# Filler products on TensorE in the routing stage of a graph and mixture-of-experts layer, with fewer rank 1 scatters between the groups and expert chunks aligned to the end of their lists

## The edit

It does three things. (1) `keep_clock` puts products of a matrix of ones by a matrix of zeros, 512 columns each, at nine places of TensorE's program: before the banks of the sum over neighbours are opened, behind that stage, at five places of the routing, and 20 of them between the chunk table and the first chunk. Their results are not read. (2) The number of rank 1 scatters behind the rank 0 scatters of a group falls from 2 to 1, and of those issued before the chunks from 15 to 13; so the last group has 9 rank 1 scatters behind its 5 of rank 0, where it had 7. (3) Null rows now lie ahead of each list, stored once early on; a chunk is aligned to the end of its list, so `store_pad` and its 16 stores behind the lists go, and the table's arithmetic is another.

```diff
-BETWEEN, EARLY = 2, 15
+BETWEEN, EARLY = 1, 13
-CAP = N + P + 3
+CAP = P + N + 3
...
+                lists = xs[r2 * RR:r2 * RR + NX * CAP, :].rearrange("(e n) d -> n e d", e=NX)
+                sp.dma_start(lists[0:P], null[:].rearrange("p (a d) -> p a d", a=1).to_broadcast([P, NX, ROW])
+                             ).then_inc(nulls_stored, 16)
...
-            sp.wait_ge(rows_known, 1)
-            for e in range(NX // 2):
-                store_pad(sp, 0, e)
             sp.wait_ge(table_done, 1)
-            sp.wait_ge(nulls_stored, 32)
-            sp.wait_ge(pads_stored[0], NX * 16)
+            sp.wait_ge(nulls_stored, 64)
             sp.wait_ge(sent[0], NT * 16)
             for c in range(NCH):
                 if c == MC:
-                    sp.wait_ge(pads_stored[1], NX * 16)
                     sp.wait_ge(sent[1], NT * 16)
                 load_chunk(c)
-                if XB <= c < XB + 2 * NX and c % 2 == 0:
-                    store_pad(sp, 1, (c - XB) // 2)
...
-            act.wait_ge(rows_known, 1)
-            for e in range(NX // 2, NX):
-                store_pad(act, 0, e)
...
+            chain(nc.vector.scalar_tensor_tensor(list_row[:, :, 0:NX], ends[:], -float(P), list_row[:, :, 0:NX],
+                                                 ALU.mult, ALU.add))
+            chain(nc.vector.tensor_tensor(to_next[:], list_row[:, :, 1:NX + 1], list_row[:, :, 0:NX], ALU.subtract))
...
+            def keep_clock(ps, n):
+                for _ in range(n):
+                    nc.tensor.matmul(ps[:], ones16[:], zeros[:], start=True, stop=True)
...
             pe.wait_ge(keys_done, 2)
+            keep_clock(spare, 6)
             for ps in agg:
                 zero(ps[:], True)
...
+            pe.wait_ge(adj_done, NBLK * NT)
+            keep_clock(m0, 8)
             pe.wait_ge(mix_added, NT)
             pe.wait_ge(h1_done, 4)
...
             graph3(0)
+            keep_clock(lg_ps, 7)
             graph3(1)
+            keep_clock(lg_ps, 14)
             transpose_tokens(0)
+            keep_clock(lg_ps, 4)
             logits(0)
             for g in range(G):
                 if g + 2 < G:
                     graph3(g + 2)
                 if g + 1 < G:
+                    pe.wait_ge(tkT_done, (g + 1) * 3)
+                    keep_clock(m0, 8)
                     transpose_tokens(g + 1)
                 positions(g)
                 if g + 1 < G:
+                    pe.wait_ge(lg_read, g + 1)
+                    keep_clock(lg_ps, 3)
                     logits(g + 1)
...
             pe.wait_ge(tkT_done, G * 3)
+            pe.wait_ge(table_done, 1)
+            keep_clock(m0, 20)
             turn_rows(0)
             turn_rows(1)
             first_layer(0)
```

More of the change, by code:

```diff
@@ L199, in build @@
         chunk_of = sb("chunk_of", [1, MC])
-        chunk_row = sb("chunk_row", [1, 2, MC])
+        chunk_row = sb("chunk_row", [1, MC])
+        list_row = sb("list_row", [1, 2, NX + 1])
+        to_next = sb("to_next", [1, 2, NX])
         stats = sb("stats", [TP, NT, 6])
@@ L254, in build @@
         row_of = sb("row_of", [1, 2 * MC], I32)
-        pad_of = sb("pad_of", [1, 2 * NX], I32)
         edges_in, z_in, gnn_in, q_in, kv_in, mix_in, ffn_in = map(sem, (
@@ L289, in build @@
             "t3_ready", "tkT_done", "lg_ready", "lg_read", "diff_done", "ex_done", "oh_done", "pos_ready", "pos_read"))
-        slot_done, cum_done, cnt_ready, rows_known, table_done = map(sem, (
-            "slot_done", "cum_done", "cnt_ready", "rows_known", "table_done"))
+        slot_done, cum_done, cnt_ready, table_done = map(sem, (
+            "slot_done", "cum_done", "cnt_ready", "table_done"))
         sent = [sem(f"sent{r2}") for r2 in range(2)]
-        pads_stored = [sem(f"pads_stored{r2}") for r2 in range(2)]
         xch_in = [sem(f"xch_in{s}") for s in range(XB)]
@@ L322, in block_out @@
             return agg[i % 3][half * H1:(half + 1) * H1, 0:4 * TP]
-        def store_pad(eng, r2, e):
-            at = eng.value_load(pad_of[0:1, r2 * NX + e:r2 * NX + e + 1], min_val=0, max_val=2 * RR - P)
-            eng.dma_start(xs[bass.ds(at, P), :], null[:]).then_inc(pads_stored[r2], 16)
         block = ctx.enter_context(nc.Block())
@@ L453, in set_tables @@
                                allow_small_or_imprecise_dtypes=True).then_inc(rows_set, 1)
-                nc.gpsimd.iota(base[:], [[RR, 2], [CAP, NX]], base=0, channel_multiplier=0,
+                nc.gpsimd.iota(base[:], [[RR, 2], [CAP, NX]], base=P, channel_multiplier=0,
                                allow_small_or_imprecise_dtypes=True)
@@ L459, in set_tables @@
                                allow_small_or_imprecise_dtypes=True)
-                nc.gpsimd.iota(chunk_row[:], [[RR, 2], [P, MC]], base=0, channel_multiplier=0,
+                nc.gpsimd.iota(list_row[:, :, NX], [[RR, 2]], base=NX * CAP + NULLS * P - MC * P, channel_multiplier=0,
+                               allow_small_or_imprecise_dtypes=True)
+                nc.gpsimd.iota(chunk_row[:], [[P, MC]], base=0, channel_multiplier=0,
                                allow_small_or_imprecise_dtypes=True).then_inc(rows_set, 1)
@@ L1071, in _ @@
             chain(nc.vector.tensor_copy(held_of[:], counts))
-            nc.vector.tensor_tensor(pad_of[:].rearrange("p (r x) -> p r x", r=2), held_of[:],
-                                    base[0:1, :].rearrange("p (r x) -> p r x", r=2), ALU.add).then_inc(rows_known, 1)
+            nc.vector.tensor_tensor(list_row[:, :, 0:NX], held_of[:], base[0:1, :].rearrange("p (r x) -> p r x", r=2),
+                                    ALU.add)
             chain(nc.vector.tensor_scalar(nch[:], held_of[:], 1.0 / P, (P - 1.0) / P - 0.5 + 0.25 / P, ALU.mult, ALU.add))
@@ L1086, in _ @@
             chain(nc.vector.tensor_reduce(expert_f[:], past[:], AX_X, ALU.add))
+            chain(nc.vector.scalar_tensor_tensor(list_row[:, :, 0:NX], ends[:], -float(P), list_row[:, :, 0:NX],
+                                                 ALU.mult, ALU.add))
+            chain(nc.vector.tensor_tensor(to_next[:], list_row[:, :, 1:NX + 1], list_row[:, :, 0:NX], ALU.subtract))
             for r2 in range(2):
                 last = nc.vector.tensor_tensor(past[:, r2, :, :], past[:, r2, :, :],
-                                               ends[:, r2:r2 + 1, :].to_broadcast([1, MC, NX]), ALU.mult)
+                                               to_next[:, r2:r2 + 1, :].to_broadcast([1, MC, NX]), ALU.mult)
             chain(last)
-            chain(nc.vector.tensor_reduce(prior[:], past[:], AX_X, ALU.max))
-            chain(nc.vector.scalar_tensor_tensor(first_row[:], prior[:], -float(P), chunk_row[:], ALU.mult, ALU.add))
-            chain(nc.vector.scalar_tensor_tensor(first_row[:], expert_f[:], float(CAP), first_row[:], ALU.mult, ALU.add))
+            chain(nc.vector.tensor_reduce(prior[:], past[:], AX_X, ALU.add))
+            for r2 in range(2):
+                last = nc.vector.scalar_tensor_tensor(first_row[:, r2, :], prior[:, r2, :], list_row[:, r2, 0:1],
+                                                      chunk_row[:], ALU.add, ALU.add)
+            chain(last)
             nc.vector.tensor_copy(row_of[:], first_row[:].rearrange("p r c -> p (r c)"))
```

## The program it belongs to

```python
xn = _layernorm(x)
x = x + gnn(xn, src, dst, w, W1, W2, W3) + mix(xn, Wq, Wkv, Wproj, bproj)
tokens = _layernorm(x)
logits = tokens @ router_w.T                   # 8 experts
rw, re = jax.lax.top_k(softmax(logits), 2)     # rank 0 and rank 1 of each token
rw = rw / rw.sum(-1, keepdims=True)
y = tokens
for e in range(8):
    h = gelu(tokens @ w1[e] + b1[e], approximate=False)
    y = y + combine[:, e:e+1] * (h @ w2[e] + b2[e])
x = x + y
```

## Where the time went without the edit

| what | value |
|---|---|
| time, median of 3 runs | 515.15 us (514.3 to 517.36) |
| the profiled execution | 517.46 us, span 515.7 us |
| TensorE (PE) busy | 441.4 us, 86% of the span |
| VectorE (DVE) busy | 325.9 us, 63% |
| ScalarE (ACT) busy | 271.6 us, 53% |
| GpSimd (POOL) busy | 235.1 us, 46% |
| granted TensorE clock over the span | 0.899 of full |

### One profiled run, no edit

How to read it: one execution, slowest core, us unless ns; L and a number is a source line. 1 busy time by engine, 2 the same in 40 slices (tenths; PEclk the granted TensorE clock), 3 DMA queues, 4 the chain that set the end, 5 groups by cost and what they waited for, 6 DMA issues and landing times.

```text
span 515.7 us, 10120 instructions
## 1 busy us (share of the span) xinstructions
PE 441.4 (86%) x3269; PEld 345.3 (67%) x3270; DVE 325.9 (63%) x878; ACT 271.6 (53%) x620; POOL 235.1 (46%) x258
## 2 busy tenths in 40 slices
PE   2999999978999999999996398740499999999992
PEld 1788887854666655666654287730498999999981
DVE  3676648754777767777741767762087888766661
ACT  1775554545777766777661458600244444444440
POOL 5035864443111111111210008788567764688884
PEclk9999999975999999999999665555599999999997
DMA  8705210936576655566673002335555543466752
GB/s 217 168 5 164 83 27 2 324 81 146 122 132 130 129 128 128 129 129 128 128 128 65 1 1 76 91 105 144 140 154 170 176 138 114 86 110 114 125 89 25
DMA packets 122450, 58.72 MB, mean 114 GB/s; under 512 B 95797, under 2 KB 119585, under 8 KB 122398
## 3 DMA queue, kind: packets, MB, share of 16 engines
q1 hardware_dynamic: 107262, 42.29, 35.1%
q0 software_dynamic: 13744, 14.39, 12.9%
q10 hardware_dynamic: 1392, 1.39, 1.1%
HBM read 19.14 MB, written 20.34 MB: 77 GB/s over the span
## 4 chain that ended last, share of the span: by engine, by line
PE 73%; DMA 8%; DVE 7%; ACT 5%; POOL 3%; issue 2%; SPq 1%; POOLq 0%; DVEq 0%; ACTq 0%
PE bank L1432 12%; PE bank L1245 11%; PE bank L1443 11%; PE bank L1234 9%; PE bank L1170 4%; DMA region_a<-region_a 4%; PE bank L1276 4%; PE bank L1180 3%; PE bank L1183 3%; PE bank L1421 3%; PE bank L1377 3%; POOL xs L544 2%; DMA rows<-in_x 2%; PE bank L1256 2%; PE bank L1192 2%
## 5 line engine op out<-in xcount | busy, mean ns | idle before, releaser
L628 ACT CAST region_a<-bank 128x500 bf16<-128x500 f32 (+1 forms) x175 | 112.0, 667 | 50.2 <-PE bank L1234 44.6
L544 POOL DMA_INDIRECT xs<-rows,slot_i x50 | 61.6, 1232 | 53.7 <-issue 49.7
L1245 PE MATMUL bank<-region_a,region_z 125*64 125x500 bf16 (+1 forms) x525 | 71.7, 369 | 3.1 <-DMA region_a<-region_a 3.1
L1234 PEld LDWEIGHTS bank<-region_a 128*128 128x128 bf16 x625 | 42.6, 104 | 47.4 <-issue 32.9
L1234 PE MATMUL bank<-region_a 128*128 128x125 bf16 x625 | 67.0, 227 | 4.7 <-ACT region_a L628 2.2
L518 POOL COPY wide<-den 125x256 f32<-125x256 f32 x25 | 11.4, 456 | 129.9 <-DVE den L930 129.9
L1432 PE MATMUL bank<-region_a,region_c 128*128 128x128 f32 x512 | 69.9, 280 | 0.7 <-ACT region_a L693 0.6
L1443 PE MATMUL bank<-region_c,region_a 128*128 128x256 f32 x256 | 66.2, 381 | 0.0
L1432 PEld LDWEIGHTS bank<-region_a,region_c 128*128 128x128 f32 x512 | 63.9, 196 | 1.5 <-ACT region_a L693 0.8
L562 POOL DMA_INDIRECT out<-region_a x32 | 55.9, 1747 | 11.5 <-issue 9.1
L1105 DVE COPY region_c<-region_w 128x1026 f32 x64 | 45.9, 717 | 22.0 <-issue 21.1
(11 more groups left out here) (215 smaller groups left out, 795.2 us busy)
## 6 DMA issues: line engine op xcount, KB each, us to landing
region_a<-xs SPq DMA_DIRECT2D x64, 130.5 KB
region_w<-in_w SPq DMA_DIRECT2D x4, 1024.0 KB, 9.7
rows<-in_x SPq DMA_DIRECT2D x5, 560.0 KB
xs<-null SPq DMA_DIRECT2D x2, 913.5 KB, 7.7
xs<-null SPq DMA_DIRECT2D x12, 130.5 KB, 4.8
ztab<-region_z SPq DMA_DIRECT2D x5, 234.4 KB
out<-region_a POOLq DMA_INDIRECT x64
xs<-rows,slot_i POOLq DMA_INDIRECT x50, 4.0
```

Of the source, the lines that this page charges most:

```text
L544: nc.gpsimd.indirect_dma_start(xs, bass.IndirectOffsetOnAxis(slot_i[:, t, r2:r2 + 1], 0), rows[:, t, :], None).then_inc(sent[r2], 16)
L628: nc.scalar.copy(to, chunk_ps[n % 2][:, 0:w * TP].rearrange("p (c t u) -> p c t u", c=w, t=NT)).then_inc(adj_done, 1)
L1234: last = nc.tensor.matmul(chunk_ps[n % 2][:, (c - lo) * TP:(c - lo + 1) * TP], loh[:, t % 2, c, :], koh[:, t % 2, c, 0:TP], start=True, st ...
L1245: last = nc.tensor.matmul(block_out(b), zparts[:, t, part, :], adjT[0:TP, t % 2, lo:hi, 0:TP], start=False, stop=False, skip_group_check=True)
```

## Expected

GpSimd's scatters, not TensorE, were taken to bound the kernel between routing and chunks, with TensorE busy from there to the end; 6.2 + 3 + 2 + 1.5 = 12.7 us saved gave 502.5 us, range 496 to 509.5.

## Timing with the edit

Faster: a run takes 1.4% less time than it did.

The changed kernel takes 508.02 us (median of 4 runs, 505.79 to 509.21) against 514.81 us before (514.3 to 517.36): a ratio of 0.9856, 95% interval 0.983 to 0.9883. The profiled execution took 508.36 us (span 506.4 us), 9.1 us less than the profiled one before, which was 2.6 us slower than its median; so what the traces add up to is more than the 6.8 us of the medians.

A forecast was written before the change was run, and what follows sets the result against it.

The forecast's parts named there:

- The scatters' order: Between routing and chunks: last rank 0 scatter 29th instead of 33rd, four places at 1.54 us, so first load 6.2 us earlier.
- The clock in routing: In routing: fillers keep the clock full, the first group's logits and transposes shorten, first scatter some 3 us earlier.
- The clock at the start of the sum over neighbours: At the start of that sum: fillers raise the clock from 0.57; about 4 us to win, 1.5 counted.
- The clock at the first chunks: At the first chunks: 6.49 us of TensorE work at clock 0.51 would be worth 3 us, 2 counted.
- The null stores: Null stores and table end before the last scatter lands, so their change is worth nothing on this path.
- The strongest way to slower: In routing: clock stays low despite fillers, which delay each group's positions past GpSimd's pace; end at about 523 us.

## Review

### Why the prediction was right in direction, and where it failed

The forecast was 502.5 us, in a range of 496 to 509.5; measured were 508.02 us against 514.81. The kernel is faster because the last scatter of rank 0 comes four places earlier (5.4 us less from the first scatter to the first chunk load) and because the filler products hold the clock in routing (3.1 us and more). It is less so than forecast mainly because the stores of null rows, now issued early, delay a gather in the first stage (3.8 us in the mean of the traces; 4.9 us by the time with these stores moved). That the null rows' change is worth nothing is the step that failed most. A second one failed as well: 2 us counted for the clock at the first chunks did not come.

- **The scatters' order: right.** The claim was that the chunk loads wait for the last scatter of rank 0, and that moving it from 33rd to 29th place saves 6.2 us. In the traces with two rank 1 scatters a group it is 53.8 to 54.2 us from the first scatter to the first chunk load, in those with one 48.2 to 48.9: 5.4 us in the mean. With the old split put back alone the kernel took 512.7 us, 4.7 more. Besides, a tail of 10.3 to 10.7 us behind the last products shrinks to 8.5 us wherever the new split is used; this was not foreseen, and its mechanism stays open.
- **The clock in routing: right.** Counted were 3 us before the first scatter. The first group's logits take 2.35 us where they took 4.37, and from graph layer 2, where routing begins, to the first scatter it is 24.4 us in every trace with fillers and 27.5 to 28.6 us in those without. From 288 to 330 us the granted clock was 0.84 to 0.92 in the five traces with fillers, 0.59 in the changed kernel without them and 0.54 in the kernel before. The Trainium skill, "TensorE: Matmul & The Clock Gate", section "What's actually happening", has as its rule that the throttled state is the default and activity releases the throttle; these traces agree.
- **The clock at the start of the sum over neighbours: the right size, by chance in part.** Counted were 1.5 of a possible 4 us. From the end of the first stage to graph layer 2 it is 171.9 to 174.3 us with fillers (mean 173.1 of five traces) and 173.5 to 175.3 us without (mean 174.5 of three): 1.4 us in the mean, though the two ranges overlap. One execution of the kernel before held the clock there without any fillers.
- **The clock at the first chunks: wrong, a term of 2 us that came to nothing.** The 20 products run when the chunk table is known, and end before the first rows come: 8.4 us before in the first trace, 6.6 to 13.8 us in the four traces with 20. The clock has fallen by then, to 0.50 from 360 to 366 us in the first trace. From the first load to the transposes of the fourth chunk it is 8.8 to 10.0 us in these four and 9.4 us without any fillers. With 52 products, which reach up to the first rows, the clock is 1.00 there and the distance 8.1 us: 0.7 to 1.9 us less, as the rows themselves still have to come.
- **The null stores: wrong, and the main thing that was missed.** The prediction said that the change of the null rows was worth nothing, since the old stores were done before the last scatter landed. That looked only at the place that they left. The new ones, 2.1 MB issued at 42 us beside 1.8 MB of null rows that were stored there before too, keep the DMA engines at eight tenths or more until 61.6 us, and the gathers of `dst` rows land in 9.8 us (median) instead of 4.9. VectorE waits 3.74 us for them, TensorE 3.33 us for VectorE, and TensorE then works at half clock for some time. The first stage ends at 108.9 to 112.6 us in five traces, 110.4 in the mean, and at 106.5 us in the mean without these stores: 3.8 us lost, 6.1 in the worst execution. With the same stores moved behind the sum over neighbours, and nothing else, the kernel took 503.15 us, 4.9 us less than the changed kernel, and the gathers landed in 5.0 us. Among the chunks the same part of the change seems to give some 2 us, as the distance from the first load to the last products is shorter by that much with either split and with or without fillers; no run shows that alone.
- That the 503.15 us lie within 0.7 us of the forecast, which had left the stores' cost out, is luck in part: the 2 us that the clock at the first chunks did not give are made up by the shorter tail (1.9 us) and by what the chunks gained otherwise, neither of which was counted.
- **The strongest way to slower** was that the clock stays low despite the fillers, and the fillers lie in each group's chain. It did not stay low: 0.84 to 0.92 in routing. The 523 us that the prediction gave for this case are not worked out there from rows.

So the change gains by the scatters' order and by the clock in routing, and gives about 4 us back, 300 us earlier, to stores that were taken for free. The sum of the gains in the traces is larger than the 6.8 us of the medians, as the two profiled executions of the kernel before were 1.4 to 2.6 us slower than its median and the second one of the changed kernel 2.9 us faster than its own.

### What to carry to other kernels

Work that is moved off one critical path lands somewhere: look at the DMA share and the in-order waits of the place that it moves to, not only of the place that it leaves. A bulk store with no deadline is to be issued where no gather with a waiter shares its time, here some 230 us later at no cost that can be seen. In this kernel fillers held the clock at the first chunks only when they reached up to them; the gap between the last filler and the first real product is the number to read.

### What the runs showed of the hardware that was not expected

- Two broadcast stores of 1044 KB from one queue doubled the time to landing of five indirect gathers from another queue (4.9 to 9.8 us), with no order between the two. The DMA engines' busy share was eight tenths or more from 43 to 61.6 us. In the Trainium skill, "DMA: Bandwidth & Descriptors", section "Issuing engines are not separate DMA queues", DMAs of all issuing engines end up on the same 16 DMA engines and interleave; the traces agree.
- A single wait of 3.33 us amid work that had kept TensorE at 1.00 was followed by half clock: 0.67 granted from 60 to 70 us. In two other traces waits of 2.0 and 2.2 us at the same place left it at 1.00, in two more waits of 2.2 and 2.6 us went with 0.83.
